# Graph attention over sorted edges: order of sums and transposes, split mask copies, and rescaling on GpSimd

## The diff under test

The rescaling of the carried state moves from VectorE to GpSimd, behind the outer product and ahead of the gathers. The copy of both masks becomes two copies, of the mask of the maxima at the head of ScalarE's group and of the mask of the sums at its end. TensorE issues the second transpose ahead of the first product, and the third and fourth ahead of the second product. VectorE's step takes the sums with fewer operations between them, and the third maximum waits for three products, not four.

```diff
--- before.py
+++ after.py
@@ -289,7 +289,9 @@
         a_w = ring("a_w")
         a_sum = ring("a_sum")
         a_gap = ring("a_gap")
+        a_resc = ring("a_resc")
         a_ring = ring("a_ring")
+        a_keep = ring("a_keep")
         a_put = ring("a_put")
         a_top = sem("a_top")
 
@@ -499,6 +501,12 @@
                                             efs[:, s].rearrange("p (g f) -> p g f", f=F).unsqueeze(2).to_broadcast([P, G, D, F]),
                                             hsrc[:, s].unsqueeze(3).to_broadcast([P, G, D, F]), ALU.mult).then_inc(a_z[s], 1)
 
+                def rescaled(j, s):
+                    pool.wait_ge(a_gap[s], j + 1)
+                    pool.wait_ge(a_exp[s], (j + 1) * NEXP)
+                    nc.gpsimd.tensor_tensor(stt[:], st[:, 1 - s, G - 1, :].rearrange("p (t c) -> p t c", t=2),
+                                            egap.unsqueeze(1).to_broadcast([P, 2, DD]), ALU.mult).then_inc(a_resc[s], 1)
+
                 fetch(0, 0, True)
                 fetch(0, 1, True)
                 outer(0, 0, True)
@@ -508,9 +516,13 @@
                 with pool.Fori(1, AHALF - 1) as j:
                     for s in range(2):
                         outer(j, s, False)
+                        rescaled(j - 1, s)
                         fetch(j + 1, s, False)
                 for s in range(2):
                     outer(AHALF - 1, s, False)
+                    rescaled(AHALF - 2, s)
+                for s in range(2):
+                    rescaled(AHALF - 1, s)
                 for s in range(2):
                     pool.wait_ge(a_put[s], 32 * AHALF)
                 pool.wait_ge(a_top, 16 * AG)
@@ -669,21 +681,26 @@
                 if piece:
                     nc.scalar.activation(egap, egap, ACT.Exp).then_inc(a_exp[s], 1)
 
-            def masks(j, s):
-                nc.scalar.activation(aring[:, s], resets[:, :, bass.ds((2 * j + s) * G, G)], ACT.Copy).then_inc(a_ring[s], 1)
+            def maxima_mask(j, s):
+                nc.scalar.activation(aring[:, s, 0], neg[:, bass.ds((2 * j + s) * G, G)], ACT.Copy).then_inc(a_ring[s], 1)
+
+            def sums_mask(j, s):
+                nc.scalar.activation(aring[:, s, 1], keep[:, bass.ds((2 * j + s) * G, G)], ACT.Copy).then_inc(a_keep[s], 1)
 
             def group(j, s):
                 b, jb = 1 - s, j - 1 + s
+                maxima_mask(j, s)
                 for k in range(G):
                     if k == G - 1:
                         weights(jb, b, 0)
                     turned(j, s, k)
-                masks(j, s)
                 weights(jb, b, 1)
-
+                sums_mask(j, s)
+
+            maxima_mask(0, 0)
             for k in range(G):
                 turned(0, 0, k)
-            masks(0, 0)
+            sums_mask(0, 0)
             group(0, 1)
             with act.Fori(1, AHALF) as j:
                 for s in range(2):
@@ -808,10 +825,12 @@
 
             def group(j, s, first):
                 turn(j, s, 0, first)
+                turn(j, s, 1, first)
+                product(j, s, 0)
+                for k in range(2, G):
+                    turn(j, s, k, first)
                 for k in range(1, G):
-                    turn(j, s, k, first)
-                    product(j, s, k - 1)
-                product(j, s, G - 1)
+                    product(j, s, k)
 
             pe.wait_ge(s_feat, 1)
             for s in range(2):
@@ -1144,11 +1163,6 @@
                     dve.wait_ge(a_exp[s], j * NEXP + piece + 1)
                     return tt(msgs[s][:, lo:hi, :], msgs[s][:, lo:hi, :], ebuf[:, lo:hi, :], ALU.mult).then_inc(a_w[s], 1)
 
-                def rescaled(j, s):
-                    dve.wait_ge(a_exp[s], j * NEXP + 3)
-                    return mark(tt(stt[:], st[:, 1 - s, G - 1, 0:2 * DD].rearrange("p (t c) -> p t c", t=2),
-                                   egap.unsqueeze(1).to_broadcast([P, 2, DD]), ALU.mult))
-
                 def running_sum(j, s, k):
                     bank = ps[:, s * G + k, :]
                     if k == 0:
@@ -1159,7 +1173,7 @@
                                                      ALU.mult, ALU.add)
                     out.then_inc(a_sum[s], 1)
 
-                def step(j, s, again, put_before):
+                def step(j, s, put_before):
 
                     b, jb = 1 - s, j - 1 + s
                     weighted(jb, b, 0)
@@ -1169,31 +1183,30 @@
                     need(m)
                     m = running_max(s, 1)
                     weighted(jb, b, 1)
-                    products(j, s, G)
+                    products(j, s, HG + 1)
                     need(m)
                     m = running_max(s, 2)
-                    if again:
-                        dve.wait_ge(a_sum[s], j * G)
-                    r = rescaled(jb, b)
+                    products(j, s, G)
                     need(m)
                     m = running_max(s, 3)
                     if put_before:
                         dve.wait_ge(a_put[b], 32 * jb)
                     dve.wait_ge(a_w[b], 2 * jb + 2)
-                    need(r)
+                    dve.wait_ge(a_resc[b], jb + 1)
                     running_sum(jb, b, 0)
+                    dve.wait_ge(a_keep[b], jb + 1)
                     need(m)
                     m = segment_max(s, 2)
                     running_sum(jb, b, 1)
                     differences(s, 3, 4)
+                    running_sum(jb, b, 2)
                     need(m)
                     m = segment_max(s, 1)
-                    running_sum(jb, b, 2)
+                    running_sum(jb, b, 3)
+                    dve.wait_ge(a_top, 16 * (2 * j + s))
                     need(m)
+                    m = segment_max(s, 0)
                     differences(s, 2, 3).then_inc(a_d[s], 1)
-                    dve.wait_ge(a_top, 16 * (2 * j + s))
-                    m = segment_max(s, 0)
-                    running_sum(jb, b, 3)
                     need(m)
                     gap(s)
                     differences(s, 0, 2).then_inc(a_d[s], 1)
@@ -1210,20 +1223,21 @@
                 gap(0)
                 differences(0, 0, 2).then_inc(a_d[0], 1)
                 dve.wait_ge(a_d[0], 2)
-                step(0, 1, False, False)
-                step(1, 0, True, False)
+                step(0, 1, False)
+                step(1, 0, False)
                 with dve.Fori(1, AHALF - 1) as j:
                     loop_start()
-                    step(j, 1, True, True)
-                    step(j + 1, 0, True, True)
+                    step(j, 1, True)
+                    step(j + 1, 0, True)
                 loop_start()
-                step(AHALF - 1, 1, True, True)
+                step(AHALF - 1, 1, True)
                 loop_start()
                 for piece in range(2):
                     weighted(AHALF - 1, 1, piece)
-                need(rescaled(AHALF - 1, 1))
+                dve.wait_ge(a_resc[1], AHALF)
                 dve.wait_ge(a_put[1], 32 * (AHALF - 1))
                 dve.wait_ge(a_w[1], 2 * AHALF)
+                dve.wait_ge(a_keep[1], AHALF)
                 for k in range(G):
                     running_sum(AHALF - 1, 1, k)
                 dve.wait_ge(a_sum[1], AHALF * G)
```

## The program it belongs to

```python
w_m = (efeat @ W_msg + b_msg).reshape(E, in_f, -1)
w_a = (efeat @ W_attn + b_attn).reshape(E, in_f, -1)
h_src = feat[src][:, :, None]
e1 = w_m * h_src
e2 = w_a * h_src
seg_max = jax.ops.segment_max(e2, dst, num_segments=N)
ex = jnp.exp(e2 - seg_max[dst])
denom = jax.ops.segment_sum(ex, dst, num_segments=N)
attn = ex / denom[dst]
ft = jax.ops.segment_sum(e1 * attn, dst, num_segments=N)
return ft.sum(axis=1)
```

## The kernel as it stood

| | us or share |
|---|---|
| time, median of 3 runs (lowest, highest) | 8529.5 (8529.1, 8530.74) |
| profiled execution's own time | 8528.73 |
| its span | 8526.9 |
| VectorE (DVE) busy | 6939.3, 81% |
| TensorE (PE) busy | 6586.8, 77% |
| GpSimd (POOL) busy | 5355.6, 63% |
| ScalarE (ACT) busy | 1828.8, 21% |

### Its profile

The page is one execution under the profiler, slowest core; times in us unless marked ns, Lnnn a source line. Parts: engine busy times, 40 slices in busy tenths (PEclk is TensorE's granted clock), DMA queues, the critical chain, the costliest instruction groups (busy, mean ns, idle before and its releaser), DMA issues.

```text
span 8526.9 us, 231137 instructions
## 1 busy us (share of the span) xinstructions
PE 6586.8 (77%) x89519; PEld 6327.6 (74%) x89519; DVE 6939.3 (81%) x13614; ACT 1828.8 (21%) x4253; POOL 5355.6 (63%) x5017
## 2 busy tenths in 40 slices
PE   6999937777777777777777772699978999599994
PEld 6999936666666666666666662699978999599994
DVE  7888858888888888888888885788866888578884
ACT  0000024444444444444444443000000000000000
POOL 4777755555555555555555555577766777667675
PEclk9999967777777777777777776899988999799997
DMA  3333223333333333333333333111111221112221
GB/s 95 92 93 93 73 57 121 123 123 123 121 120 122 123 123 122 120 122 122 123 123 121 122 120 99 57 52 52 51 34 47 52 51 51 29 50 52 52 52 24
DMA packets 809008, 747.17 MB, mean 88 GB/s; under 512 B 217376, under 2 KB 769120, under 8 KB 808896
## 3 DMA queue, kind: packets, MB, share of 16 engines
q1 hardware_dynamic: 649088, 653.49, 23.1%
q0 software_dynamic: 154864, 90.47, 6.6%
q10 hardware_dynamic: 5008, 2.59, 0.1%
HBM read 229.59 MB, written 519.73 MB: 88 GB/s over the span
## 4 chain that ended last, share of the span: by engine, by line
PE 57%; DVE 25%; issue 9%; POOL 4%; ACT 3%; DMA 1%; DVEq 1%; ACTq 0%; SPq 0%; POOLq 0%
PE ps L753 34%; PE ps L803 14%; PE ps L796 9%; DVE amax_room L1126 5%; DVE flat L1158 3%; POOL got L437 2%; DVE flat L867 2%; DVE msg L1032 2%; DVE spare L1131 2%; DVE run L1053 2%; DVE stt L867 2%; DVE wide_buf L1021 1%; DVE flat L1021 1%; DVE raw L867 1%; DVE junk L1059 1%
## 5 line engine op out<-in xcount | busy, mean ns | idle before, releaser
L437 POOL DMA_INDIRECT msg<-feat,cidx x2016 | 1981.8, 983 | 913.5 <-issue 799.5
L437 POOL DMA_INDIRECT hsrc<-feat,aidx x1568 | 1529.9, 976 | 1631.8 <-DMA aidx<-src_sorted 1244.1
L753 PE MATMUL ps<-parts,wide_buf 128*128 128x112 bf16 x37632 | 1878.0, 213 | 292.3 <-DVE wide_buf L1021 292.3
L796 PE MATMUL ps<-idm,z_room 128*102 128x128 f32 x4704 | 1120.7, 364 | 1269.0 <-DVE flat L867 1023.2
L753 PEld LDWEIGHTS ps<-parts,wide_buf 128*128 128x128 bf16 x37632 | 1863.9, 98 | 298.2 <-issue 269.6
L803 PE MATMUL ps<-wsb,zT 102*128 102x192 f32 (+1 forms) x9408 | 2048.4, 373 | 1.6 <-ACT zT L661 1.6
L803 PEld LDWEIGHTS ps<-wsb,zT 102*128 102x128 f32 x9408 | 1972.5, 245 | 6.8 <-ACT zT L661 2.4
L753 PE MATMUL ps<-parts,flat 128*128 128x112 bf16 x37632 | 1868.8, 213 | 28.1 <-DVE flat L1021 28.1
L753 PEld LDWEIGHTS ps<-parts,flat 128*128 128x128 bf16 x37632 | 1854.9, 98 | 32.0 <-DVE flat L1021 32.0
L796 PEld LDWEIGHTS ps<-idm,z_room 128*102 128x102 f32 x4704 | 684.1, 169 | 1507.1 <-issue 616.2
L661 ACT ACTIVATE zT<-ps 102x384 f32<-102x384 f32 x1568 | 768.7, 490 | 2338.6 <-PE ps L796 2338.4
(11 more groups left out here) (210 smaller groups left out, 4278.9 us busy)
## 6 DMA issues: line engine op xcount, KB each, us to landing
state_tab<-flat SPq DMA_DIRECT2D x784, 512.0 KB, 3.6
raw<-quot_tab SPq DMA_DIRECT2D x224, 512.0 KB
run_tab<-run SPq DMA_DIRECT2D x224, 224.0 KB
top_tab<-spare SPq DMA_DIRECT2D x392, 128.0 KB, 3.6
msg<-feat,cidx POOLq DMA_INDIRECT x2016
hsrc<-feat,aidx POOLq DMA_INDIRECT x1568, 2.3
efs<-in_ef SPq DMA_DIRECT2D x392, 34.0 KB, 2.0
msg<-in_x,cidx POOLq DMA_INDIRECT x672
```

The lines of the kernel that those rows point to most:

```text
L437: return pool.indirect_dma_start(dest, None, table, rows_at(idx))
L753: last = nc.tensor.matmul(slot[s][:, t, 0:QW].rearrange("p (q c) -> p q c", c=D), hot[s][:, m, t * P:(t + 1) * P], parts[:, m * Q:(m + 1) ...
L796: last = nc.tensor.transpose(ps[0:CW, s * G + k, c * P:(c + 1) * P], z[:, s, k, FROM[c] * F:FROM[c] * F + CW], idm[:])
```

## Expected

The prediction took GpSimd's loop to bound the attention stage. GpSimd's 0.12 us of waiting and 0.1 us of index wait made about 0.22 us x 392 = 86 us: 8,443 us, 8 times in 10 between 8,320 and 8,550.

## On the chip

New time over old: 0.9781, so faster.

| | before | after |
|---|---|---|
| time, median (lowest, highest), us | 8529.37 (8525.4, 8532.44) | 8342.05 (8339.79, 8344.41) |
| ratio, 95% interval | | 0.9781 [0.977, 0.9791] |
| granted TensorE clock, mean share of full speed, 1400 to 4600 us | 0.79 | 0.85 |
| groups in 1400 to 4600 us (loads of `aidx`; one more or less makes 0.03 us) | 313, 10.22 us each | 328, 9.76 us each |

The kernel is 187 us faster. The attention's 392 groups at 0.46 us less each make 180 us of it.

What follows compares the result with a forecast made beforehand.

Steps and rivals of the forecast that it cites:

- GpSimd would bound the stage: Attention stage: GpSimd's own loop, no longer and no shorter after the change, would set the time of each group.
- its rescaling would fit into the wait for indices: GpSimd's loop: the moved rescaling, estimated at about 0.98 us, would fit into the 3.17 us wait for indices.
- the 0.1 us put down for the wait for indices: GpSimd's loop: index wait 0.1 us a group shorter, with writes of states and tops further ahead of the load.
- 0.12 of GpSimd's waits for VectorE: GpSimd's loop: its 0.12 us a group of waiting for VectorE could still be won.
- 10.1 of the 10.2 us a group: GpSimd's loop before: outer product 2.07, index wait 3.17, gathers 3.89 and issue 0.95 us, read as nearly the whole group.
- The other side: Attention stage: first sum waiting for GpSimd forbids fast groups; mean 10.35 us, about 8,588 us; slower given 0.20.
- the 8.9 us groups: TensorE, ScalarE and VectorE chain: 8.9 us between second transposes where TensorE is fast, 11.0 where slow; fast might become 10.0.

## Looking back

### Why the prediction was right in direction and wrong in size

**The cause of the measured outcome.** The loop through VectorE, TensorE and ScalarE set the kernel before. The change shortened it so far that GpSimd's loop of outer product, load of indices and gathers ends last now, at 9.76 us a group where there were 10.22. That is 0.46 us x 392 groups = 180 of the 187 us. Two runs show it: with the indices loaded a group ahead, which takes their wait out of GpSimd's loop, the kernel before stayed where it was (8525.4 us, ratio 0.9994 [0.9984, 1.0003]), and the changed kernel fell to 8099.29 us. So the change is worth at least 430 us to the loop that it acts on, and GpSimd's loop lets 187 of them through. TensorE's granted clock was higher there too (0.87 in the 8099.29 us kernel, 0.79 before, means over 1400 to 4600 us); what share of the 430 us is the clock's was not separated.

**Right: GpSimd would bound the stage, and its rescaling would fit into the wait for indices.** In the changed kernel the chain of waits runs through GpSimd's gathers and outer products, and its waits for VectorE and ScalarE are under 0.1 us a group. The rescaling took 1.27 us where the prediction worked out 0.98 from the outer product's time for each element; it lies inside the wait, so the 0.29 us cost nothing here.

**Wrong: the 0.1 us put down for the wait for indices.** This is the term that was mis-sized. The prediction expected 0.22 us a group: 0.12 of GpSimd's waits for VectorE and 0.1 of a shorter index wait, 86 us in all, 8,443 us. From the end of the outer product to the first gather there were 3.17 us before and 2.68 after, so the term was 0.49 us, about five times its size. The waits for VectorE vanished as expected (0.12 us before, 0.01 after, 1400 to 4600 us), and about as much was lost to the four gathers, which took 4.97 us with their issue in place of 4.89. No working led to the 0.1, and the kernel before held one: the time from the load to the first gather was 2.92 us in the mean but 2.44 in the groups whose state writes were 3.7 us or more ahead. Writes that far ahead in every group were therefore worth 0.48 us. The loads alone landed in 2.2 us in the median before and in 1.6 after, which is the best time that the prediction itself had read.

**The step behind it: a wait was read as a part of GpSimd's loop with a length of its own.** The prediction summed GpSimd's pieces to 10.1 of the 10.2 us a group, which looked like a loop at its limit. But that wait stretched with the phase of the other loop: when GpSimd followed closely on VectorE, SyncE sent the state writes (two of 512 KB a group) just ahead of the load of indices. With VectorE ahead, they leave 4.58 us before it in the mean, not 3.19. That the distance sets the time was shown by holding the state writes back in the changed kernel: at 3.23 us the time from load to first gather went from 2.43 back to 2.89 us, and the kernel to 8484.9 us, 143 of the 187 us. In that run the tops moved nearer too, but with the tops alone held back, to 1.40 us in the mean, and the states at 5.06 us, the time stayed at 2.47 us. Whether tops count once the states are near was not separated.

The Trainium skill, "DMA: Bandwidth & Descriptors", section "Queues, rings and completion order", says that an engine takes descriptors of a ring in order, and that a transfer's completion signal lands only after every earlier write of that DMA engine. The runs agree as far as they go: the first reader of a 2 KB load behind 1 MB of writes started 0.46 us later when the writes left 1.35 us nearer to the load. Which of the two rules does it, no run here separates.

**The other side did not come about.** The prediction feared that the first sum, tied to GpSimd, would forbid the 8.9 us groups that made up for those of 11.0 us. Measured on VectorE, from one group's first sum to the next (1400 to 4600 us), 77 of 312 groups took 8.9 to 9.1 us before and 152 took 10.9 us or more. After the change none took less than 9.2 us, so the short ones are gone as feared; but 315 of 327 took 9.2 to 10.1 us, so the long ones are gone too. The loop through VectorE, TensorE and ScalarE had lost them itself: with the indices loaded a group ahead in the changed kernel, all lie between 8.8 and 10.0 us (3000 to 3800 us). The rescaling alone shows the milder form of this fear, for there GpSimd waits for ScalarE's exponential and VectorE for GpSimd, and it still made the kernel 83 us faster (8448.04 us).

**The halves.** Order and mask copies alone gave 61 us (8469.98 us): the mask's wait of 0.65 us a group went, but the rescaling and the last maximum now come behind three products that stand behind the last transpose, and VectorE waited 0.15 us for products and 0.34 us longer for exponentials. Both halves together gave somewhat more than their sum of 144 us. Why they add up to more is not shown by a run of its own.

### What to carry to other kernels

Where two loops of nearly the same length run side by side, take the long wait out of one of them in an experiment: a loop that can be shortened without a change in the time was following, however full its account looks. A wait for a small load is not a constant, so look at what the same queue sent just ahead of it, and at how that distance moves when another engine gets faster. Here the next gain is plain: with the indices loaded a group ahead the changed kernel takes 8099.29 us.

### What the runs showed of the hardware

A load of 2 KB took 2.43 us from issue to its first reader with the state writes 4.58 us ahead, and 2.89 us with them 3.23 us ahead, while 128 KB of tops at 1.40 us, with the states at 5.06, made no difference beyond 0.04 us. Within the kernel before, the mean was 3.24 us with the states 2.5 to 2.8 us ahead, 2.67 with 3.2 to 3.7, and 2.44 over the groups with 3.7 us or more, which is what the changed kernel has in the mean.

GpSimd's product of two inputs took 1.27 us for 512 elements a partition and 2.07 us for 1,088, so the time is not in proportion to the elements. The Trainium skill, "GPSIMD Engine Reference", section 3.1, gives about 2.6 cycles an element for such an instruction, an estimate of 1.1 us for 512 and 2.4 us for 1,088 at its 1.2 GHz. The trace has more than that for the first and less for the second, so here the rows decide.

Once in 28 groups GpSimd stood idle for 2.18 us between the group's first gather and its second, and not for 0.30 us. In the changed kernel this happened 12 times in 1400 to 4600 us, and those 12 groups took 11.4 to 11.7 us from outer product to outer product where the median was 9.7; at about 1.9 us each, that is an estimate of 27 us over the 392 groups. The other kernels have a gap of 2.2 us too, but the fastest has one of 1.6 us, also once in 28 groups; what it is stays open.
